# Gated cross attention on one core: the last tile's gate and context by column halves in turn, and its second sum of squares on DVE

## The chip, the cores and the metric

The kernel runs on one core of a Trainium2 chip. The metric is device time in microseconds. The kernel before took 174.0 us, the median of 3 runs (173.86 to 174.09).

## The reference, cut to what matters

For each of 4 batches, `x` is 512 x 512 and `ctx` is 512 x 256, all float32:

```python
memory_proj    = ctx @ W_mem.T                                # 512 x 512
attn           = softmax(x @ memory_proj.T / sqrt(512))
memory_context = attn @ memory_proj
gate  = sigmoid(concat([x, memory_context]) @ W_gate.T + b_gate)
fused = x + gate * memory_context
out   = fused * rsqrt(mean(fused * fused, axis=-1) + 1e-6) * norm_w
```

## The kernel before, in words

Every float32 product is taken as three matmuls on a high part and a remainder of each operand (`product`, lines 530 to 534: hi·hi, hi·lo, lo·hi). A batch is 4 row tiles of 128 rows by 512 columns. The attention result is kept transposed and projected to 256 rows (`ct`). Two products follow per tile. The gate is `x` times the first half of the gate weights (`gate_x`, 4 pieces of 3 matmuls) plus `ct` times a weight product made once (`gate_c`, 2 pieces of 3). The context is `ct` times `W_mem` (`context`, 2 pieces of 3, with a factor 0.5 folded in). PSUM has four banks `gate` and four banks `work`.

The elementwise part of a tile is a chain over three engines. DVE adds the bias to the gate bank (`gate_sum`, line 775). ACT takes tanh of half of it in place (`tanh`, line 418), which with the factor 0.5 above replaces the sigmoid. DVE makes (tanh + 1) times the context bank (`gated_context`, line 783). The row tile `x` is added (`fuse`: POOL at line 321 for tiles 0 to 2, DVE at line 792 for tile 3). ACT squares and sums (`square`, line 427, with a separate accumulator read). POOL adds epsilon (line 326) and takes the power -1/2 (`root`, line 330). The rows are then multiplied by the root and by `norm_w`, on DVE in one instruction (`scaled_rows`, line 798), and stored.

All engines run instruction streams in an order written out by hand and are tied by semaphores. In the last batch there is no later batch to hide behind, and the order is that of `last_epilogue`, one on ACT (lines 460 to 481) and one on DVE (lines 831 to 859), with `finish_last_rows` on POOL. The last tile's columns are cut in two pieces there: `LAST_PIECES` has five entries, tiles 0, 1 and 2 whole and tile 3 as columns 0 to 255 (piece 3) and 256 to 511 (piece 4). On PE the gate of tile 3 is made over all 512 columns, and its context follows in two halves:

```python
gate_x(b, 3)
for e in range(KE):
    gate_c(b, 3, e)
for i in range(3, len(LAST_PIECES)):
    for e in range(KE):
        last_context(b, i, e)
```

Tile 2 is weighted by `norm_w` on DVE (line 840) and scaled by the root on ACT (line 471). Tile 3 is weighted whole on DVE (line 850), the two partial means are added on DVE (line 853), POOL takes the root, and then DVE scales piece 3 (line 858, stored by SP at line 287) while ACT scales piece 4 (line 478, stored from ACT's own queue at line 481).

Of the kernel before, what the change touches and what calls it, by code (L numbers as in the profile page):

```python
# [28 lines left out]
P = 128  # L29
# [3 lines left out]
def bass_gated_cross_attention(  # L33
# [23 lines left out]
    DVE_FUSED = TN - POOL_FUSED  # L57

# [5 lines left out]
    with ExitStack() as stack:  # L64
# [59 lines left out]
        context_bank = [work[2], work[3], work[0], work[1]]  # L124
        last_context_bank = [work[0], work[1], work[2], work[3], work[1]]
# [81 lines left out]
        def _(sp):  # L207
# [77 lines left out]
            n, cols = LAST_PIECES[3]  # L285
            sp.wait_ge(rows_done, TN * b + 3)
            sp.dma_start(out[b, n * P:(n + 1) * P, cols], rows[:, n, cols]).then_inc(stored[3], 16)
# [5 lines left out]
        def _(pool):  # L293
# [49 lines left out]
            def finish_last_rows(b):  # L343

                fuse(b, 0)
                for n in range(TN - 1):
                    if n + 1 < POOL_FUSED:
                        fuse(b, n + 1)
                    mean_and_eps(b, n)
                    pool.wait_ge(eps_done, TN * b + n + 1)  # L350
                    root(n, n)
                mean_and_eps(b, TN - 1)
                pool.wait_ge(halves_done, 1)
                root(TN - 1, TN)
# [21 lines left out]
        def _(act):  # L376
# [44 lines left out]
            def square(b, i):  # L421
                n, cols = pieces(b)[i]
                if i < POOL_FUSED:
                    act.wait_ge(pool_fused_done, POOL_FUSED * b + i + 1)
                else:
                    act.wait_ge(fused_done, DVE_FUSED * b + i - POOL_FUSED + 1)
                nc.scalar.activation(v[:, n % 2, cols], rows[:, n, cols], ACT.Square, scale=SCALE,  # L427
                                     accum_out=mean_sq[:, i:i + 1]).then_inc(mean_done, 1)
# [31 lines left out]
            def last_epilogue(b):  # L460
                tanh(b, 0)
                tanh(b, 1)
                square(b, 0)
                tanh(b, 2)
                square(b, 1)
                square(b, 2)
                tanh(b, 3)
                tanh(b, 4)
                act.wait_ge(weighted_done, 1)
                act.wait_ge(rstd_done, TN * b + 3)  # L470
                nc.scalar.activation(rows[:, 2, :], z[:, 0, :], ACT.Copy, scale=rstd[:, 2:3])\
                    .then_inc(act_rows_done, 1)
                square(b, 3)
                square(b, 4)
                n, cols = LAST_PIECES[TN]
                act.wait_ge(weighted_done, 2)
                act.wait_ge(rstd_done, TN * (b + 1))
                nc.scalar.activation(rows[:, n, cols], z[:, 1, cols], ACT.Copy, scale=rstd[:, n:n + 1])\
                    .then_inc(act_rows_done, 1)
                act.wait_ge(act_rows_done, 2)  # L480
                act.dma_start(out[b, n * P:(n + 1) * P, cols], rows[:, n, cols]).then_inc(stored[TN], 16)
# [47 lines left out]
        def _(pe):  # L529
# [142 lines left out]

            def last_context(b, i, e):
# [48 lines left out]
            gate_x(b, 3)  # L722
            for e in range(KE):
                gate_c(b, 3, e)
            for i in range(3, len(LAST_PIECES)):
                for e in range(KE):
                    last_context(b, i, e)

        @block.vector
        def _(dve):  # L730
# [39 lines left out]
            def gate_sum(b, i):  # L770
                n, cols = pieces(b)[i]
                dve.wait_ge(gate_done, TN * b + n + 1)
                if n >= 2:
                    dve.wait_ge(v_done, TN * b + n - 1)
                nc.vector.tensor_tensor(z[:, n % 2, cols], gate[n][:, cols], bias[:, cols], ALU.add)\  # L775
                    .then_inc(z_done, 1)
# [10 lines left out]
            def fuse(b, i):  # L787
                n, cols = pieces(b)[i]
                if i == POOL_FUSED:
                    dve.wait_ge(x_loaded, 16 * (b + 1))  # L790
# [40 lines left out]
            def last_epilogue(b):  # L831
# [5 lines left out]
                gated_context(b, 2)  # L837
                scaled_rows(b, 0)
                dve.wait_ge(pool_fused_done, POOL_FUSED * (b + 1))
                nc.vector.tensor_tensor(z[:, 0, :], rows[:, 2, :], normw[:, :], ALU.mult).then_inc(weighted_done, 1)  # L840
                scaled_rows(b, 1)
                gate_sum(b, 3)
                gate_sum(b, 4)
                gated_context(b, 3)
                fuse(b, 3)
                gated_context(b, 4)
                fuse(b, 4)
                n = TN - 1
                dve.wait_ge(fused_done, DVE_FUSED * b + 2)
                nc.vector.tensor_tensor(z[:, 1, :], rows[:, n, :], normw[:, :], ALU.mult).then_inc(weighted_done, 1)  # L850
                dve.wait_ge(eps_done, TN * b + TN)
                dve.wait_ge(mean_done, TN * b + TN + 1)
                nc.vector.tensor_tensor(mean_eps[:, TN:TN + 1], mean_sq[:, TN:TN + 1], mean_eps[:, n:n + 1],  # L853
                                        ALU.add).then_inc(halves_done, 1)
                _, cols = LAST_PIECES[n]
                dve.wait_ge(weighted_done, 2)
                dve.wait_ge(rstd_done, TN * (b + 1))
                nc.vector.tensor_scalar(rows[:, n, cols], z[:, 1, cols], rstd[:, n:n + 1], None, ALU.mult)\
                    .then_inc(rows_done, 1)
# [94 lines left out]
```

## Time and profile before

| what | value |
|---|---|
| median of 3 runs | 174.0 us |
| the profiled execution | 174.01 us |
| its span | 171.9 us |
| mean granted TensorE clock | 0.994 |
| PE busy | 164.6 us, 96% |
| DVE busy | 97.3 us, 57% |
| ACT busy | 78.2 us, 45% |
| POOL busy | 71.6 us, 42% |

The span is the time from the first to the last record of the profiled execution; what the execution took beyond it is 174.01 - 171.9 = 2.11 us. Busy shares are means over the whole kernel. In a timeline row the first number is the start in us from the span's start, the second the duration in us; a bracket at the end gives how long the engine had sat idle and what released it. Where two instructions follow each other without a wait, the records overlap a little, so the distance of two starts is shorter than a duration.

### The profile page before, as it was taken

Reading aid. Unit: us, or ns where it says so; the run is one execution under the profiler, and the core shown is the slowest. Engines: PE = TensorE matmul, PEld = TensorE weight load, DVE = VectorE, ACT = ScalarE, POOL = GpSimd, SP = SyncE. Lnnn points to the kernel's source line nnn. Section 1 sums busy time; section 2 is a strip of 40 time slices with the busy share of each in tenths; the row PEclk is TensorE's granted clock in tenths of the full one; section 3 lists DMA queues with packets and bytes.
Section 4 is the critical chain, followed back from the end, with each engine's and each line's share of the span. In section 5 each row is a group of like instructions: output and inputs, shape, how many; then the busy total and the mean of one; then the engine's idle time right before and its main releaser. Section 6 shows DMA issues by size and latency. Waiting matters only on the chain.

```text
span 171.9 us, 2085 instructions
## 1 busy us (share of the span) xinstructions
PE 164.6 (96%) x728; PEld 134.3 (78%) x728; DVE 97.3 (57%) x171; ACT 78.2 (45%) x165; POOL 71.6 (42%) x80
## 2 busy tenths in 40 slices
PE   7999999999999999999999999999999999999950
PEld 2688888888888888888888888888888888888850
DVE  0687475623269969111379969011289878025782
ACT  2577746833742278014741477015160573114542
POOL 1000911972950298703940498505000593003941
PEclk9999999999999999999999999999999999999997
DMA  2999898063316864390302865430004766610033
GB/s 89 327 374 409 293 236 350 0 244 122 121 37 254 217 231 154 103 332 28 122 0 69 214 208 205 161 126 0 0 0 108 180 205 244 180 64 0 6 134 110
DMA packets 12923, 26.88 MB, mean 156 GB/s; under 512 B 1264, under 2 KB 5104, under 8 KB 12528
## 3 DMA queue, kind: packets, MB, share of 16 engines
q1 hardware_dynamic: 12768, 26.61, 46.9%
q8 instruction: 6, 0.10, 0.3%
q10 hardware_dynamic: 144, 0.13, 0.2%
q14 instruction: 5, 0.04, 0.1%
HBM read 19.40 MB, written 7.34 MB: 156 GB/s over the span
## 4 chain that ended last, share of the span: by engine, by line
PE 91%; POOL 3%; DVE 1%; issue 1%; ACT 1%; POOLq 0%; DVEq 0%; ACTq 0%
PE work L534 15%; PE work L532 15%; PE work L533 15%; PE gate L534 12%; PE gate L532 12%; PE gate L533 12%; PE gate L685 3%; POOL rows L321 1%; PE work L551 1%; PE gate L568 1%; PE work L556 1%; PE gate L572 1%; PE gate L577 1%; PE work L561 1%; PE work L627 1%
## 5 line engine op out<-in xcount | busy, mean ns | idle before, releaser
L321 POOL TENSOR_TENSOR rows<-v,rows 128x512 f32<-128x512 f32 x12 | 15.5, 1294 | 47.5 <-DVE v L783 47.4
L733 DVE TENSOR_TENSOR ct_lo<-work,ct_hi 128x512 fp32r<-128x512 f32 x8 | 5.5, 692 | 30.3 <-ACT ct_hi L458 30.3
L532 PE MATMUL gate<-wg_hi,xt_hi 128*128 128x512 f32 x56 | 21.9, 391 | 0.0
L534 PE MATMUL gate<-wg_hi,xt_lo 128*128 128x512 f32 x56 | 21.8, 389 | 0.0
L533 PE MATMUL gate<-wg_lo,xt_hi 128*128 128x512 f32 x56 | 21.8, 389 | 0.0
L303 POOL TENSOR_TENSOR ctxt_lo<-ctxt_raw,ctxt_hi 128x512 fp32r<-128x512 f32 x8 | 13.8, 1750 | 17.1 <-ACT ctxt_hi L395 17.1
L458 ACT ACTIVATE ct_hi<-work 128x512 fp32r<-128x512 f32 x8 | 4.8, 598 | 33.2 <-PE work L534 33.2
L418 ACT ACTIVATE z<-z 128x512 f32<-128x512 f32 (+1 forms) x17 | 10.0, 601 | 19.8 <-DVE z L775 19.8
L303 POOL TENSOR_TENSOR ctx_lo<-ctx_raw,ctx_hi 128x512 fp32r<-128x512 f32 x8 | 10.1, 1289 | 20.5 <-ACT ctx_hi L404 20.5
L303 POOL TENSOR_TENSOR xt_lo<-xt_raw,xt_hi 128x512 fp32r<-128x512 f32 x12 | 15.2, 1298 | 7.2 <-ACT xt_hi L413 7.0
L441 ACT ACTIVATE prob<-work,neg_max 128x512 f32<-128x512 f32 x16 | 11.0, 689 | 12.7 <-DVE neg_max L760 12.7
L783 DVE SCALAR_TENSOR_TENSOR v<-z,work 128x512 f32<-128x512 f32 (+1 forms) x17 | 11.1, 655 | 6.3 <-ACT z L418 6.0
L427 ACT ACTIVATE v<-rows 128x512 f32<-128x512 f32 (+1 forms) x17 | 10.3, 604 | 9.4 <-POOL rows L321 8.7
L760 DVE TENSOR_REDUCE neg_max<-work 128x1 f32<-128x512 f32 x16 | 11.0, 692 | 5.9 <-PE work L534 5.6
L330 POOL TENSOR_TENSOR rstd<-mean_eps,minus_half 128x1 f32<-128x1 f32 x16 | 12.8, 800 | 2.0 <-DVE mean_eps L853 0.8
L804 DVE SCALAR_TENSOR_TENSOR xw_lo<-work,xw_hi 128x512 fp32r<-128x512 f32 x8 | 5.4, 691 | 13.2 <-ACT xw_hi L436 13.2
L533 PE MATMUL work<-wmt_lo,ct_hi 128*128 128x512 f32 (+1 forms) x34 | 12.8, 376 | 0.0
L534 PE MATMUL work<-wmt_hi,ct_lo 128*128 128x512 f32 (+1 forms) x34 | 12.8, 376 | 0.0
L532 PE MATMUL work<-wmt_hi,ct_hi 128*128 128x512 f32 (+1 forms) x34 | 12.8, 376 | 0.0
L532 PE MATMUL work<-ctxt_hi,xw_hi 128*128 128x512 f32 x32 | 12.4, 389 | 0.0
L533 PE MATMUL work<-ctxt_lo,xw_hi 128*128 128x512 f32 x32 | 12.4, 389 | 0.0
L534 PE MATMUL work<-ctxt_hi,xw_lo 128*128 128x512 f32 x32 | 12.4, 389 | 0.0
(95 smaller groups left out, 391.2 us busy)
## 6 DMA issues: line engine op xcount, KB each, us to landing
rows<-x_dram SPq DMA_DIRECT2D x4, 1024.0 KB, 5.6
out_dram<-rows SPq DMA_DIRECT2D x15, 256.0 KB, 2.1
xt_raw<-x_t_dram SPq DMA_DIRECT2D x3, 1024.0 KB, 4.8
blocks<-raw_then_blocks SPq DMA_DIRECT2D x24, 128.0 KB, 2.3
raw_then_blocks<-blocks SPq DMA_DIRECT2D x6, 512.0 KB, 4.3
ctxt_raw<-ctx_t_dram SPq DMA_DIRECT2D x4, 512.0 KB, 4.1
ctx_raw<-ctx_dram SPq DMA_DIRECT2D x4, 512.0 KB, 5.8
xt_raw<-x_t_dram SPq DMA_DIRECT2D x4, 256.0 KB, 5.3
```

The lines of the kernel that those rows point to most:

```text
L303: nc.gpsimd.tensor_tensor(lo, raw, hi.bitcast(F32), ALU.subtract).then_inc(ready, slices)
L321: nc.gpsimd.tensor_tensor(rows[:, n, cols], v[:, n % 2, cols], rows[:, n, cols], ALU.add)\
L330: nc.gpsimd.tensor_tensor(rstd[:, n:n + 1], mean_eps[:, i:i + 1], minus_half[:, :], ALU.pow).then_inc(rstd_done, 1)
L418: nc.scalar.activation(z[:, n % 2, cols], z[:, n % 2, cols], ACT.Tanh, scale=0.5)\
L427: nc.scalar.activation(v[:, n % 2, cols], rows[:, n, cols], ACT.Square, scale=SCALE, accum_out=mean_sq[:, i:i + 1]).then_inc(mean_done, 1)
L441: nc.scalar.activation(prob[:, n, :], tile_bank[n][:, :], ACT.Exp, bias=neg_max[:, n:n + 1], accum_out=row_sum[:, n:n + 1]).then_inc(exp_d ...
L532: nc.tensor.matmul(bank, w_hi, m_hi, start=start, stop=False)
L533: nc.tensor.matmul(bank, w_hi, m_lo, start=False, stop=False)
L534: return nc.tensor.matmul(bank, w_lo, m_hi, start=False, stop=stop)
L733: nc.vector.tensor_tensor(lo, whole, hi.bitcast(F32), ALU.subtract).then_inc(done, 1)
L760: nc.vector.tensor_reduce(neg_max[:, n:n + 1], tile_bank[n][:, :], AX.X, ALU.max, negate=True)\
L783: nc.vector.scalar_tensor_tensor(out=v[:, n % 2, cols], in0=z[:, n % 2, cols], scalar=1.0, in1=(last_context_bank if b == B - 1 else conte ...
```

## The change

It touches only the last batch, from the third tile on. On PE the tile 3 is made as gate of piece 3, context of piece 3, gate of piece 4, context of piece 4; the gate of piece 4 goes to the bank `gate[0]`, which tile 0 left. Tile 2 is fused on DVE and no longer on POOL (`LAST_POOL_FUSED = 2`). On DVE the orders of the steps are new. The sum of squares of piece 4 is one DVE instruction, `tensor_tensor_reduce`, whose initial value is the mean of piece 3 with epsilon; it takes the place of ACT's square of piece 4 and of the sum of the two halves. Piece 3 is weighted on DVE and scaled and stored by ACT; piece 4 is weighted and scaled by DVE in one instruction and stored by SP.

```diff
+    LAST_POOL_FUSED = 2
+        last_gate_bank = [gate[0], gate[1], gate[2], gate[3], gate[0]]
 # SP, the end
-            n, cols = LAST_PIECES[3]
+            n, cols = LAST_PIECES[TN]
             sp.wait_ge(rows_done, TN * b + 3)
-            ...then_inc(stored[3], 16)
+            ...then_inc(stored[TN], 16)
 # POOL, finish_last_rows
-                    if n + 1 < POOL_FUSED:
+                    if n + 1 < LAST_POOL_FUSED:
 # ACT, last_epilogue
                 square(b, 2)
                 tanh(b, 3)
-                tanh(b, 4)
                 act.wait_ge(weighted_done, 1)
                 act.wait_ge(rstd_done, TN * b + 3)
                 nc.scalar.activation(rows[:, 2, :], z[:, 0, :], ACT.Copy, scale=rstd[:, 2:3])\
                     .then_inc(act_rows_done, 1)
+                tanh(b, 4)
                 square(b, 3)
-                square(b, 4)
-                n, cols = LAST_PIECES[TN]
+                n, cols = LAST_PIECES[TN - 1]
 # PE
+            def last_gate(b, i):
+                n, cols = LAST_PIECES[i]
+                ns = slice(n * P, (n + 1) * P)
+                if i == TN - 1:
+                    pe.wait_ge(z_done, TN * b)
+                else:
+                    pe.wait_ge(z_done, TN * b + 1)
+                for k in range(KD):
+                    product(last_gate_bank[i][:, cols], xt_hi[:, b % 2, k, ns], xt_lo[:, b % 2, k, ns],
+                            wg1_hi[:, k, cols], wg1_lo[:, k, cols], k == 0, False)
+                for e in range(KE):
+                    last = product(last_gate_bank[i][:, cols], ct_hi[:, e, ns], ct_lo[:, e, ns],
+                                   wgm_hi[:, e, cols], wgm_lo[:, e, cols], False, e == KE - 1)
+                last.then_inc(gate_done, 1)
-            gate_x(b, 3)
-            for e in range(KE):
-                gate_c(b, 3, e)
-            for i in range(3, len(LAST_PIECES)):
+            for i in range(TN - 1, len(LAST_PIECES)):
+                last_gate(b, i)
                 for e in range(KE):
                     last_context(b, i, e)
 # DVE, last_epilogue
                 gated_context(b, 2)
+                fuse(b, 2)
                 scaled_rows(b, 0)
-                dve.wait_ge(pool_fused_done, POOL_FUSED * (b + 1))
-                nc.vector.tensor_tensor(z[:, 0, :], rows[:, 2, :], normw[:, :], ALU.mult).then_inc(weighted_done, 1)
                 scaled_rows(b, 1)
                 gate_sum(b, 3)
-                gate_sum(b, 4)
+                dve.wait_ge(fused_done, DVE_FUSED * b + 1)
+                nc.vector.tensor_tensor(z[:, 0, :], rows[:, 2, :], normw[:, :], ALU.mult).then_inc(weighted_done, 1)
                 gated_context(b, 3)
                 fuse(b, 3)
+                gate_sum(b, 4)
+                n, cols = LAST_PIECES[TN - 1]
+                dve.wait_ge(fused_done, DVE_FUSED * b + 2)
+                nc.vector.tensor_tensor(z[:, 1, cols], rows[:, n, cols], normw[:, cols], ALU.mult)\
+                    .then_inc(weighted_done, 1)
                 gated_context(b, 4)
                 fuse(b, 4)
-                n = TN - 1
-                dve.wait_ge(fused_done, DVE_FUSED * b + 2)
-                nc.vector.tensor_tensor(z[:, 1, :], rows[:, n, :], normw[:, :], ALU.mult).then_inc(weighted_done, 1)
+                n, cols = LAST_PIECES[TN]
+                dve.wait_ge(fused_done, DVE_FUSED * b + 3)
                 dve.wait_ge(eps_done, TN * b + TN)
-                dve.wait_ge(mean_done, TN * b + TN + 1)
-                nc.vector.tensor_tensor(mean_eps[:, TN:TN + 1], mean_sq[:, TN:TN + 1], mean_eps[:, n:n + 1],
-                                        ALU.add).then_inc(halves_done, 1)
-                _, cols = LAST_PIECES[n]
-                dve.wait_ge(weighted_done, 2)
-                dve.wait_ge(rstd_done, TN * (b + 1))
-                nc.vector.tensor_scalar(rows[:, n, cols], z[:, 1, cols], rstd[:, n:n + 1], None, ALU.mult)\
-                    .then_inc(rows_done, 1)
+                nc.vector.tensor_tensor_reduce(out=v[:, 1, cols], in0=rows[:, n, cols], in1=rows[:, n, cols],
+                                               scale=1.0 / D, scalar=mean_eps[:, n:n + 1], op0=ALU.mult, op1=ALU.add,
+                                               accum_out=mean_eps[:, TN:TN + 1]).then_inc(halves_done, 1)
+                scaled_rows(b, TN)
```

The rest of the diff renames counts (`gate_sum` waits for `gate_done` by piece, `square` and `fuse` use `LAST_POOL_FUSED` in the last batch) and swaps the semaphores of the two last stores.

## Rows read from the trace of the kernel before

**Rows 1.** Chain that ended last, two of its steps: start, us, engine, output, line.
```profile
161.22 1.26 POOL rows L321
...
164.74 0.43 DVE z L775
```
**Rows 2.** Timeline of PE, last tile: start, us, engine, line, operation, tiles, count.
```profile
160.16 0.39 PE L532 MATMUL gate<-wg_hi,xt_hi 128*128 128x512 f32 x1
...
164.24 0.28 PE L532 MATMUL work<-wmt_hi,ct_hi 128*128 128x256 f32 x1
...
165.55 0.28 PE L534 MATMUL work<-wmt_hi,ct_lo 128*128 128x256 f32 x1
```
**Rows 3.** Timeline of DVE, the last batch's end.
```profile
160.43 0.69 DVE L783 SCALAR_TENSOR_TENSOR v<-z,work 128x512 f32<-128x512 f32 x1 [0.74 <-ACT z L418]
161.26 1.78 DVE L798 SCALAR_TENSOR_TENSOR rows<-rows,rstd,normw 128x512 f32<-128x512 f32 x1
...
164.07 0.75 DVE L798 SCALAR_TENSOR_TENSOR rows<-rows,rstd,normw 128x512 f32<-128x512 f32 x1 [0.44 <-POOL rstd L330]
164.74 0.75 DVE L775 TENSOR_TENSOR z<-gate,bias 128x256 f32<-128x256 f32 x2
165.64 0.42 DVE L783 SCALAR_TENSOR_TENSOR v<-z,work 128x256 f32<-128x256 f32 x1 [0.15 <-ACT z L418]
166.17 0.43 DVE L792 TENSOR_TENSOR rows<-v,rows 128x256 f32<-128x256 f32 x1
...
166.96 0.42 DVE L792 TENSOR_TENSOR rows<-v,rows 128x256 f32<-128x256 f32 x1
167.42 0.69 DVE L850 TENSOR_TENSOR z<-rows,normw 128x512 f32<-128x512 f32 x1
168.03 0.16 DVE L853 TENSOR_TENSOR mean_eps<-mean_sq,mean_eps 128x1 f32<-128x1 f32 x1
168.92 0.35 DVE L858 TENSOR_SCALAR rows<-z,rstd 128x256 f32<-128x256 f32 x1 [0.73 <-POOL rstd L330]
```
**Rows 4.** Timeline of POOL, the last batch's end.
```profile
160.68 0.55 POOL L330 TENSOR_TENSOR rstd<-mean_eps,minus_half 128x1 f32<-128x1 f32 x1
...
163.16 0.88 POOL L330 TENSOR_TENSOR rstd<-mean_eps,minus_half 128x1 f32<-128x1 f32 x1
...
167.22 0.22 POOL L326 TENSOR_TENSOR mean_eps<-mean_sq,eps 128x1 f32<-128x1 f32 x1 [1.98 <-ACT v L427]
168.27 0.55 POOL L330 TENSOR_TENSOR rstd<-mean_eps,minus_half 128x1 f32<-128x1 f32 x1 [0.84 <-DVE mean_eps L853]
```
**Rows 5.** Timeline of ACT, the last batch's end.
```profile
161.02 0.19 ACT L427 ACTIVATION_READ_ACCUMULATOR v<-rows 128x1 f32 x1
...
165.19 0.75 ACT L418 ACTIVATE z<-z 128x256 f32<-128x256 f32 x2 [1.95 <-DVE z L775]
165.85 0.70 ACT L471 ACTIVATE rows<-z,rstd 128x512 f32<-128x512 f32 x1
...
168.91 0.51 ACT L478 ACTIVATE rows<-z,rstd 128x256 f32<-128x256 f32 x1 [0.98 <-POOL rstd L330]
```
**Rows 6.** Timeline of DVE, first batch's epilogue: the same operations on whole tiles.
```profile
62.84 0.69 DVE L783 SCALAR_TENSOR_TENSOR v<-z,work 128x512 f32<-128x512 f32 x1 [0.64 <-ACT z L418]
63.63 0.69 DVE L792 TENSOR_TENSOR rows<-v,rows 128x512 f32<-128x512 f32 x1
64.24 0.75 DVE L798 SCALAR_TENSOR_TENSOR rows<-rows,rstd,normw 128x512 f32<-128x512 f32 x1
```
**Rows 7.** Timeline of POOL beside it.
```profile
63.80 0.94 POOL L330 TENSOR_TENSOR rstd<-mean_eps,minus_half 128x1 f32<-128x1 f32 x1
64.71 0.33 POOL L326 TENSOR_TENSOR mean_eps<-mean_sq,eps 128x1 f32<-128x1 f32 x1
```
**Rows 8.** Timeline of the queues of SP and ACT, the last two stores.
```profile
169.31 0.33 SPq L287 DMA_DIRECT2D out_dram<-rows  x1
...
169.45 0.37 ACTq L481 DMA_DIRECT2D out_dram<-rows  x1
```

More of the change, by code:

```diff
@@ L284, in _ @@
             sp.dma_start(out[b, 2 * P:3 * P, :], rows[:, 2, :]).then_inc(stored[2], 16)
-            n, cols = LAST_PIECES[3]
+            n, cols = LAST_PIECES[TN]
             sp.wait_ge(rows_done, TN * b + 3)
-            sp.dma_start(out[b, n * P:(n + 1) * P, cols], rows[:, n, cols]).then_inc(stored[3], 16)
+            sp.dma_start(out[b, n * P:(n + 1) * P, cols], rows[:, n, cols]).then_inc(stored[TN], 16)
             for i in range(TN):
@@ L422, in square @@
                 n, cols = pieces(b)[i]
-                if i < POOL_FUSED:
+                on_pool = LAST_POOL_FUSED if b == B - 1 else POOL_FUSED
+                if i < on_pool:
                     act.wait_ge(pool_fused_done, POOL_FUSED * b + i + 1)
                 else:
-                    act.wait_ge(fused_done, DVE_FUSED * b + i - POOL_FUSED + 1)
+                    act.wait_ge(fused_done, DVE_FUSED * b + i - on_pool + 1)
                 nc.scalar.activation(v[:, n % 2, cols], rows[:, n, cols], ACT.Square, scale=SCALE,
@@ L480, in last_epilogue @@
                 act.wait_ge(act_rows_done, 2)
-                act.dma_start(out[b, n * P:(n + 1) * P, cols], rows[:, n, cols]).then_inc(stored[TN], 16)
+                act.dma_start(out[b, n * P:(n + 1) * P, cols], rows[:, n, cols]).then_inc(stored[TN - 1], 16)
             ctxt_first_parts(0)
@@ L771, in gate_sum @@
                 n, cols = pieces(b)[i]
-                dve.wait_ge(gate_done, TN * b + n + 1)
+                dve.wait_ge(gate_done, TN * b + i + 1)
                 if n >= 2:
                     dve.wait_ge(v_done, TN * b + n - 1)
-                nc.vector.tensor_tensor(z[:, n % 2, cols], gate[n][:, cols], bias[:, cols], ALU.add)\
+                bank = last_gate_bank[i] if b == B - 1 else gate[n]
+                nc.vector.tensor_tensor(z[:, n % 2, cols], bank[:, cols], bias[:, cols], ALU.add)\
                     .then_inc(z_done, 1)
@@ L788, in fuse @@
                 n, cols = pieces(b)[i]
-                if i == POOL_FUSED:
+                if i == (LAST_POOL_FUSED if b == B - 1 else POOL_FUSED):
                     dve.wait_ge(x_loaded, 16 * (b + 1))
```

## The prediction
> **What bounds the kernel now.** I read three views. The shares of the page come first: PE is busy 96% of the span, so until its last matmul the order on PE sets the time, and the change leaves everything before 160.16 us as it is. The chain of waits comes second. From 161.22 us it leaves PE and runs through POOL: the fuse of tile 2, then the small operations that give tile 1's root, and only then the gate sum of piece 3 at 164.74 [rows 1]. The timelines of the tail come third and show why. The last gate matmul started one pitch before 164.24, at 164.01, and ended at about 164.40 [rows 2], but DVE stood before `scaled_rows` of tile 1, which waited for POOL's root and ran from 164.07 [rows 3, 4]. From 164.74 the elementwise chain of two half tiles is serial: sum, tanh, gated context and fuse twice, then the weighting, the sum of the two means, POOL's root, and the scaling and store. The last matmul ends at 165.55 + 0.28 = 165.83, the last instruction of the root starts at 168.27, the last store is issued at 169.45 [rows 2, 4, 8], and the span ends 2.45 us after that. So what counts is when POOL's last root can start.
>
> **Pitches and prices that I use.** A 128x256 matmul follows the one before in (165.55 - 164.24) / 11 = 0.119 us; the 18 whole-width ones take (164.24 - 160.16) / 18 = 0.227 [rows 2]. On DVE a half-width operation takes 0.42 and the next may start 0.33 to 0.34 after it; a whole-width one takes 0.69 and passes on after 0.61, with the root as a pointer 0.75 and 0.67 [rows 3, 6]. A fuse behind the gated context on which it depends starts 0.53 after it at half width (165.64 to 166.17) and 0.79 at whole width (62.84 to 63.63); another dependent pair took 0.46 (166.96 to 167.42) [rows 3, 6]. A half-width tanh costs 0.45 from the gate sum's end to the next step: 0.03 and 0.42 [rows 3, 5]. POOL and DVE get in each other's way when both read two SBUF operands: `scaled_rows` of tile 0 took 1.78 and not 0.75 while POOL fused tile 2 (until 162.48) [rows 1, 3], and a root that began inside DVE's fuse took 0.94 and not 0.55, ending 0.42 after that fuse did [rows 6, 7]. A small addition inside such an operation ends 0.05 after it (64.24 + 0.75 against 64.71 + 0.33) [rows 6, 7]. The gate sum, with one operand in PSUM, held POOL up nowhere I looked.
>
> **PE's order.** Removed: 18 matmuls of 512 columns and 12 of 256. Added: 2 x 18 gate and 12 context matmuls of 256, 48 in all. From 160.16 the last starts 47 x 0.119 later, at 165.75, and ends at 166.03: 0.2 us more PE work than before. But the gate of piece 3 is ready after 17 pitches, at 160.16 + 2.02 + 0.28 = 162.46 (before, 164.40), its context at 163.2, the gate of piece 4 after 41 pitches at 165.32, its context at 166.03. The two waits on the gate banks are long satisfied: all gate sums of the batch before and that of tile 0 are done. So this work moves 1.9 us of the elementwise chain under the matmuls and exposes 0.2.
>
> **DVE's queue, step by step.** (1) Gated context of tile 2 starts at 160.43 as before. (2) The added fuse starts 0.79 later, 161.22, and ends at 161.91. POOL's fuse of this tile, 1.26 in the chain [rows 1], is gone, and with it the hold-up of 1.78 - 0.75 = 1.03. (3) `scaled_rows` 0 starts 0.61 on, 161.83, and ends at 162.58. (4) On POOL the addition for tile 1 arrives at about 161.29 (161.02 + 0.19 [rows 5], and 0.08 to the next engine), inside the new fuse, and ends at 161.96; the root starts at 162.03 inside `scaled_rows` 0 and ends 0.42 after it, 163.0. (5) `scaled_rows` 1 waits for that root: 163.03 to 163.78, that is 1.04 us earlier than before. (6) Gate sum 3 at 163.70, no longer limited by PE. (7) The weighting of tile 2 at 164.03 (0.69). Beside it ACT's tanh of piece 3 runs from 164.15 to 164.57. (8) Gated context 3 at 164.64, fuse 3 at 165.17. (9) Gate sum 4 is next in the queue, at 165.51. PE had it ready at 165.35, so DVE's queue and not PE is late here, by 0.16. It ends at 165.93. (10) Tanh 4 from 165.96 to 166.38; in its shadow DVE weights piece 3 (165.85 to 166.27), so that costs nothing; without the tanh as cover it would cost 0.34. (11) Gated context 4 at 166.41 (context ready at 166.03), fuse 4 at 166.94, against 166.96 before. Up to here the net gain is 0.02: PE's earlier first half is nearly all spent on the fuse, the rows and the weighting that now stand before gate sum 4.
>
> **The end of the chain.** Before: from fuse 4, 0.46 to the whole-width weighting, 0.61 to the sum of the means, 0.16 of it and 0.08 to the root's start [rows 3, 4]: 1.31. After: 0.46, the multiply-and-sum, 0.08. Its duration stands in no row. From below it is the half-width two-operand product without a pointer, 0.42 [rows 3]. From above it is 0.42 plus a second pass over 256 elements, 0.69 - 0.42 = 0.27 [rows 3, 6], and an accumulator read like ACT's, 0.19 [rows 5]: 0.88. I take 0.48, the half-width product plus what the root's pointer adds to a whole one (0.75 - 0.69 = 0.06), since the pointer of the initial value is the only thing the operands show; the ends are kept for the range. That gives 1.02, 0.29 less than before, and the root starts at 166.94 + 1.02 = 167.96 in place of 168.27.
>
> The Trainium skill ("Vector Engine (DVE) Microarchitecture Reference", section Points that are easy to get wrong) warns that the scalar-tensor-tensor shape with two SBUF sources that are not bf16 runs at half throughput. In this case's trace that rule does not hold for the plain operation: `scaled_rows`, with two such sources, takes 0.75 against 0.69 for the plain product [rows 6]. It may hold for one that sums; that is rival A below.
>
> **What else must be in time.** The multiply-and-sum also waits for piece 3's mean with epsilon. ACT squares piece 3 after tanh 4: 166.29 to about 166.79 with the accumulator read, POOL adds epsilon from 166.87 in 0.22 [rows 4, 5], or, held by fuse 4 (166.94 to 167.36), until 167.41. The multiply-and-sum is due at 167.40: it costs nothing to 0.05. ACT's scaled copy of tile 2 now stands ahead of tanh 4. It needs the weighting (164.72) and tile 2's root. Tile 2's mean is there at about 162.7; POOL gets to it at 163.0, just as `scaled_rows` 1 begins, so its root comes at 164.2 or, if the addition is held, at 165.1. The copy takes 0.70 [rows 5], so it ends by 165.87, before 165.96. That is tight, and rival C.
>
> **After the root** ACT's copy and store are what they were (0.09 + 0.51 + 0.03). DVE's last operation is now 0.42 + 0.06 = 0.48 and not 0.35 [rows 3], so SP's store is issued within 0.01 of ACT's, where it was 0.14 ahead [rows 8]. If the two then share the transfer to the end this costs between -0.05 and +0.15; I take 0, as they overlapped nearly whole before.
>
> **Sum.** -0.02 - 0.29 = -0.31 us on the profiled execution's 174.01, which is the median (174.0) to 0.01: 173.7 us.
>
> **Rivals.**
> A: the multiply-and-sum runs at half rate or as two instructions: +0.19 to +0.40, so 173.9 to 174.1, say 173.95. For it: it alone writes both a stream and a sum. Against it: DVE's other forms all cost one element per step.
> B: DVE's queue isn't late, because POOL's small operations slip between DVE's; gate sum 4 starts at 165.35, the multiply-and-sum takes 0.42, and the time is 173.7 - 0.16 - 0.06 = 173.5. Against it: every root of the trace that met a two-operand DVE instruction took 0.88 or more [rows 4, 7].
> C, slower than before: ACT's queue is held by tile 2's root. If the addition of tile 2 is held past `scaled_rows` 1 and by the weighting too, it ends at 164.77, the root starts at 164.84, meets fuse 3 (165.17 to 165.59) and ends at 166.0. The copy then runs to 166.73 and tanh 4 starts at 166.76, 0.80 late: 173.7 + 0.8 = 174.5. It costs from a root later than about 165.2, and the kernel is slower than before from about 165.5. For it: DVE's SBUF operations stand nearly back to back from 161.2 to 164.7. Against it: a root that starts before 164.72 is out by 165.15.
>
> **How the numbers follow.** Forecast 0.50 (173.5 to 173.85), A 0.17, B 0.18, C 0.15. A measurement of this kernel can tell about 0.2% from no change, 0.35 us, so faster means below 173.65 and slower above 174.35. B and half of the forecast's case (0.24) lie below: 0.42. The rest of the forecast (0.26) and nearly all of A (0.16) are the same: 0.42. C and a tail of A: 0.16. The range leaves out most of C and a little beyond B: 173.35 to 174.2.
>
> **What would show it.** Gate sum 4 within 0.15 of 165.5 and released by nothing on PE; `scaled_rows` 0 at 0.75; tile 1's root at 163.0; the multiply-and-sum at 0.42 to 0.55; POOL's last root at 167.9 to 168.0; both last stores issued at 169.15. I am wrong if tanh 4 waits behind the copy of tile 2, if the multiply-and-sum takes over 0.7, or if the span ends more than 2.6 us after the last issue.

## The result and the profile after

The changed kernel took 173.26 us (median of 6 runs, 172.94 to 173.48) against 173.94 for the kernel before (6 runs, 173.68 to 174.09). The ratio is 0.9965 with a 95% interval of 0.9953 to 0.9977, so it is faster by 0.61 us (0.40 to 0.82); the medians differ by 0.68. I had forecast 173.7 with a range of 173.35 to 174.2: the direction was right, the gain was twice the forecast, and the time lies 0.09 us below the range.

| | before | after |
|---|---|---|
| profiled execution | 174.01 us | 172.94 us |
| its span | 171.87 | 171.15 |
| time beyond the span | 2.14 | 1.79 |

The page of a profile rounds the span to 0.1 us, which is too coarse here; the 2.11 us of the kernel before were worked out from it. The view by windows gives its end to 0.01. Its last stretch, from 160 us to the end, before and then after (bounds, length, busy time of each engine, clock, DMA share, GB/s):

```profile
160.00:171.87 11.87, 5.83 (x32) 4.88 (x30) 7.21 (x13) 4.69 (x13) 5.76 (x10) 0.92 0.25 90
160.00:171.15 11.15, 5.65 (x48) 5.45 (x46) 7.00 (x15) 3.92 (x10) 4.21 (x9) 0.91 0.27 96
```

The timeline of DVE in the changed kernel, last tiles (columns as in [rows 3]):

```profile
160.01 0.69 DVE L799 SCALAR_TENSOR_TENSOR v<-z,work 128x512 f32<-128x512 f32 x1 [0.74 <-ACT z L420]
160.80 0.69 DVE L808 TENSOR_TENSOR rows<-v,rows 128x512 f32<-128x512 f32 x1
161.41 0.74 DVE L814 SCALAR_TENSOR_TENSOR rows<-rows,rstd,normw 128x512 f32<-128x512 f32 x1
162.60 0.75 DVE L814 SCALAR_TENSOR_TENSOR rows<-rows,rstd,normw 128x512 f32<-128x512 f32 x1 [0.44 <-POOL rstd L332]
163.27 0.42 DVE L791 TENSOR_TENSOR z<-gate,bias 128x256 f32<-128x256 f32 x1
163.60 0.68 DVE L859 TENSOR_TENSOR z<-rows,normw 128x512 f32<-128x512 f32 x1
164.20 0.42 DVE L799 SCALAR_TENSOR_TENSOR v<-z,work 128x256 f32<-128x256 f32 x1
164.65 0.42 DVE L808 TENSOR_TENSOR rows<-v,rows 128x256 f32<-128x256 f32 x1
165.00 0.42 DVE L791 TENSOR_TENSOR z<-gate,bias 128x256 f32<-128x256 f32 x1
165.33 0.41 DVE L865 TENSOR_TENSOR z<-rows,normw 128x256 f32<-128x256 f32 x1
165.90 0.42 DVE L799 SCALAR_TENSOR_TENSOR v<-z,work 128x256 f32<-128x256 f32 x1 [0.15 <-ACT z L420]
166.35 0.45 DVE L808 TENSOR_TENSOR rows<-v,rows 128x256 f32<-128x256 f32 x1
166.84 0.48 DVE L872 CUSTOM_DVE_ANT_0 v<-rows,mean_eps 128x256 f32<-128x256 f32 x1
167.25 0.08 DVE L872 DVE_READ_ACCUMULATOR2_ANT mean_eps<- 128x1 f32 x1
168.00 0.48 DVE L814 SCALAR_TENSOR_TENSOR rows<-rows,rstd,normw 128x256 f32<-128x256 f32 x1 [0.67 <-POOL rstd L332]
```

The whole list stands 0.42 us earlier than before already in its first row (160.01 against 160.43 [rows 3]), ahead of anything that the change touches. So I count everything in the tail from the start of gated context 2, DVE's first row here, and call that point G. The row's 1.78 us `scaled_rows` of before [rows 3] is gone (0.74 at 161.41), gate sum 3 starts at G + 3.26 in place of G + 4.31, and gate sum 4 (165.00) has no bracket: DVE did not wait for it. The multiply-and-sum is recorded as two instructions, 0.48 and 0.08.

The timelines of POOL and of ACT's and SP's queues in the same kernel:

```profile
160.87 0.67 POOL L328 TENSOR_TENSOR mean_eps<-mean_sq,eps 128x1 f32<-128x1 f32 x1
161.62 0.94 POOL L332 TENSOR_TENSOR rstd<-mean_eps,minus_half 128x1 f32<-128x1 f32 x1
...
167.41 0.55 POOL L332 TENSOR_TENSOR rstd<-mean_eps,minus_half 128x1 f32<-128x1 f32 x1 [0.88 <-DVE mean_eps L872]
```
```profile
164.32 0.72 ACT L473 ACTIVATE rows<-z,rstd 128x512 f32<-128x512 f32 x1 [0.18 <-DVE z L859]
165.45 0.42 ACT L420 ACTIVATE z<-z 128x256 f32<-128x256 f32 x1 [0.40 <-DVE z L791]
...
168.60 0.37 ACTq L483 DMA_DIRECT2D out_dram<-rows  x1
```
```profile
168.51 0.33 SPq L289 DMA_DIRECT2D out_dram<-rows  x1
```

POOL's two small operations for tile 1 take 0.67 and 0.94 inside DVE's two-operand instructions, as foreseen. The last root starts at G + 7.40, before at G + 7.84 [rows 3, 4]: 0.44 earlier. The last store is issued at G + 8.59, before at G + 9.02 [rows 8]: 0.43. The span ends at G + 11.14 against G + 11.44: 0.30. The two profiled executions differ by 1.07 us: 0.42 ahead of G, 0.30 in the tail and 0.35 beyond the span. The tail does not account for 0.61, and that was the question for the experiments.

### The profile page after: what moved, and what is told of

Same layout as the page of the kernel before. It is cut to its first block, busy times and chain, and to the rows that moved or that the text cites. A ratio compares the mean times of both kernels' runs of the same rounds, so it can differ in the third digit from the quotient of the medians.

```text
span 171.1 us, 2119 instructions
## 1 busy us (share of the span) xinstructions
PE 164.5 (96%) x746; PEld 134.9 (79%) x746; DVE 97.2 (57%) x173; ACT 77.7 (45%) x163; POOL 70.6 (41%) x79
## 4 chain that ended last, share of the span: by engine, by line
PE 96%; ACT 1%; issue 1%; DVE 0%; POOLq 0%; POOL 0%; ACTq 0%
PE work L536 16%; PE work L535 16%; PE work L534 16%; PE gate L536 13%; PE gate L535 13%; PE gate L534 13%; PE gate L702 3%; PE work L553 1%; PE work L563 1%; PE work L558 1%; PE gate L579 1%; PE gate L574 1%; PE gate L570 1%; PE work L629 1%; POOLq L65 0%
## 5 line engine op out<-in xcount | busy, mean ns | idle before, releaser
L323 POOL TENSOR_TENSOR rows<-v,rows 128x512 f32<-128x512 f32 x11 | 14.3, 1296 | 47.5 <-DVE v L799 47.4
L534 PE MATMUL gate<-wg_hi,xt_hi 128*128 128x512 f32 (+1 forms) x60 | 22.6, 377 | 0.0
L536 PE MATMUL gate<-wg_hi,xt_lo 128*128 128x512 f32 (+1 forms) x60 | 22.5, 375 | 0.0
L535 PE MATMUL gate<-wg_lo,xt_hi 128*128 128x512 f32 (+1 forms) x60 | 22.5, 375 | 0.0
L535 PEld LDWEIGHTS gate<-wg_lo,xt_hi 128*128 128x128 f32 x60 | 11.3, 188 | 2.1
L534 PEld LDWEIGHTS gate<-wg_hi,xt_hi 128*128 128x128 f32 x60 | 11.3, 188 | 2.0
L536 PEld LDWEIGHTS gate<-wg_hi,xt_lo 128*128 128x128 f32 x60 | 11.3, 188 | 2.0
L534 PE MATMUL gate<-wgm_hi,ct_hi 128*128 128x512 f32 (+1 forms) x34 | 12.8, 377 | 0.0
L535 PE MATMUL gate<-wgm_lo,ct_hi 128*128 128x512 f32 (+1 forms) x34 | 12.8, 377 | 0.0
L536 PE MATMUL gate<-wgm_hi,ct_lo 128*128 128x512 f32 (+1 forms) x34 | 12.8, 377 | 0.0
```

The lines of the kernel that those rows point to most:

```text
L323: nc.gpsimd.tensor_tensor(rows[:, n, cols], v[:, n % 2, cols], rows[:, n, cols], ALU.add)\
L534: nc.tensor.matmul(bank, w_hi, m_hi, start=start, stop=False)
L535: nc.tensor.matmul(bank, w_hi, m_lo, start=False, stop=False)
L536: return nc.tensor.matmul(bank, w_lo, m_hi, start=False, stop=stop)
```

## The experiments

All runs of a kernel list their time and their span. Their difference, the time beyond the span, scatters by some 0.05 us only, far less than the time itself, although these spans are listed to 0.1 us. In the table the means are over the runs of each kernel, and "root" is the start of POOL's last root after G in the profiled execution. The kernel before ran beside each group (29, 29, 29, 21 and 8 runs, means 173.86 to 174.03, beyond the span 2.11 to 2.14); the table has its first group. Its mean span was 171.72 beside e1 to e4, 171.79 beside e5 to e8, 171.88 beside e9 to e11, 171.82 beside e12 to e14 and 171.91 beside e15 and e16, and differences of spans below are taken within a group.

| kernel | n | ratio (95%) | span | beyond | root | ACT records |
|---|---|---|---|---|---|---|
| before | 29 | 1 | 171.72 | 2.14 | 7.84 | 165 |
| e1, the change | 5 | 0.9962 (0.9950 to 0.9974) | 171.50 | 1.76 | 7.40 | 163 |
| e2, square on ACT | 11 | 1.0001 (0.9991 to 1.0011) | 171.75 | 2.14 | 7.71 | 165 |
| e3, whole gate | 11 | 0.9999 (0.9991 to 1.0008) | 172.11 | 1.78 | 8.15 | 163 |
| e4, PE's order alone | 12 | 1.0012 (1.0000 to 1.0023) | 171.99 | 2.13 | 7.92 | 165 |
| e5, unused sum | 11 | 1.0000 (0.9991 to 1.0008) | 171.82 | 2.12 | 7.87 | 165 |
| e6, unused product | 12 | 1.0017 (1.0008 to 1.0026) | 172.17 | 2.12 | 7.90 | 165 |
| e7, fuse 2 on POOL | 12 | 1.0003 (0.9993 to 1.0012) | 172.22 | 1.79 | 8.20 | 163 |
| e8, cut at 320 | 5 | 0.9952 (0.9940 to 0.9964) | 171.36 | 1.79 | 7.66 | 163 |
| e9, ACT +2 at the end | 12 | 0.9979 (0.9969 to 0.9988) | 171.47 | 2.12 | 7.40 | 165 |
| e10, ACT +2 early | 12 | 0.9977 (0.9967 to 0.9988) | 171.45 | 2.12 | 7.39 | 165 |
| e11, before, square gone | 12 | 0.9988 (0.9977 to 0.9998) | 171.93 | 1.81 | 7.86 | 163 |
| e12, ACT +1 | 9 | 0.9965 (0.9955 to 0.9975) | 171.38 | 2.00 | 7.40 | 164 |
| e13, ACT +4 | 7 | 0.9959 (0.9947 to 0.9972) | 171.41 | 1.81 | 7.39 | 167 |
| e14, ACT +12 | 10 | 0.9967 (0.9954 to 0.9981) | 171.56 | 1.79 | 7.40 | 175 |
| e15, ACT +3 | 5 | 0.9966 (0.9942 to 0.9989) | 171.46 | 1.95 | 7.40 | 166 |
| e16, ACT +6 | 4 | 0.9958 (0.9939 to 0.9978) | 171.40 | 1.77 to 2.07 | 7.40 | 169 |

**e1, the change again.** 

> The changed kernel again. Counting from the first gate matmul of tile 3 to the start of the last root, the kernel before took 8.11 us and the changed one 7.67; the span ended 0.38 earlier by that count, but the medians differ by 0.68. Theory R (the rest is the run: the first weight transfers landed earlier in the profiled execution): the tail shows 7.67 again, and the time over more rounds is 0.4 to 0.5 us below the kernel before. Rival O (something outside the tail changed too, in the part of the time beyond the span, 2.11 us before and 1.84 after): the difference stays at 0.6 to 0.7 and the time beyond the span is again 0.3 less.

The tail showed 7.40 from G again, the ratio stayed, and the time beyond the span was 1.76 against 2.14. Theory R fell and rival O stood. Against 29 runs of the kernel before, the span is shorter by 0.22 and the rest by 0.37. The span's part is a little smaller than the tail's 0.30, by less than what the opening scatters from run to run (last section). In the kernels below that hold the whole change and differ on ACT alone (e9, e10, e12 to e16) it is 0.26 to 0.51.

**e2, the second square back on ACT.**

```diff
-                nc.vector.tensor_tensor_reduce(out=v[:, 1, cols], ...).then_inc(halves_done, 1)
+                dve.wait_ge(mean_done, TN * b + TN + 1)
+                nc.vector.tensor_tensor(mean_eps[:, TN:TN + 1], mean_sq[:, TN:TN + 1], mean_eps[:, n:n + 1],
+                                        ALU.add).then_inc(halves_done, 1)
 # ACT
                 square(b, 3)
+                square(b, 4)
```

> The changed kernel with the second sum of squares back on ACT and the sum of the two halves back on DVE. Theory (0.48 us of multiply-and-sum replace a square with accumulator read and a one-column sum on two engines): fuse 4 ends at 7.06 after the first gate matmul, the square starts at 7.10, its accumulator is read by 7.60, the sum on DVE ends at 7.80, the root starts at 7.88, so +0.21 us against the changed kernel. Rival (the custom instruction also changes what lies beyond the span): the time beyond the span goes back to 2.1 as well, and the sum is +0.5. Rival (the multiply-and-sum gives nothing, only the weighting of half the columns did): +-0.1.

The profile shows the two engines in turn. DVE and then ACT in e2's timeline:

```profile
166.82 0.45 DVE L809 TENSOR_TENSOR rows<-v,rows 128x256 f32<-128x256 f32 x1
167.95 0.16 DVE L874 TENSOR_TENSOR mean_eps<-mean_sq,mean_eps 128x1 f32<-128x1 f32 x1 [0.67 <-ACT v L430]
```
```profile
167.31 0.42 ACT L430 ACTIVATE v<-rows 128x256 f32<-128x256 f32 x1 [0.57 <-DVE rows L809]
167.63 0.19 ACT L430 ACTIVATION_READ_ACCUMULATOR v<-rows 128x1 f32 x1
```

From fuse 4 to the root's start it takes 1.37 us here and 1.06 with the multiply-and-sum. The root is 0.31 later than in the change, 0.10 more than expected. The square starts 0.04 after fuse 4's end, as I had it; the hand-over from ACT's accumulator read (its end 167.82) to DVE's sum takes 0.13, where I had put 0.04, and that is the difference. The kernel as a whole lost all of its gain (ratio 1.0001), which the tail's 0.31 cannot do; the other half is the time beyond the span, back at 2.14. So the multiply-and-sum is worth 0.31 in the tail, and something that comes and goes with it 0.36 beyond the span.

**e3, the gate of tile 3 in one piece.**

```diff
+            gate_x(b, 3)
+            for e in range(KE):
+                gate_c(b, 3, e)
             for i in range(TN - 1, len(LAST_PIECES)):
-                last_gate(b, i)
 # DVE, gate_sum: waits for gate_done by tile and reads the bank gate[n]
```

> The changed kernel with the gate of tile 3 over all 512 columns, then the two context halves, as in the kernel before. Theory (the early first half carries the change): gate ready 4.25 after the first gate matmul, gate sum 3 at 4.28, then DVE in its order: weighting of tile 2 at 4.61, gated context 3 at 5.22, fuse 3 at 5.67, gate sum 4 at 6.02, gated context 4 at 6.92, fuse 4 at 7.37, multiply-and-sum at 7.86, root at 8.43: +0.76 us against the changed kernel, so slower than the kernel before by about 0.3. Rival (the gain comes from the end of the chain alone, as my prediction had it: 0.02 of 0.31 from the order on PE): +0.0 to +0.2 against the changed kernel.

The root started at G + 8.15, 0.75 later than in the change. DVE's timeline shows the new wait:

```profile
162.88 0.75 DVE L816 SCALAR_TENSOR_TENSOR rows<-rows,rstd,normw 128x512 f32<-128x512 f32 x1 [0.44 <-POOL rstd L332]
164.30 0.42 DVE L793 TENSOR_TENSOR z<-gate,bias 128x256 f32<-128x256 f32 x1 [0.67 <-PE gate L536]
```

Gate sum 3 is released by PE, 0.67 after DVE was free, and from there DVE's queue runs as in the change, later by the same amount. In time e3 equals the kernel before (0.9999): 0.39 longer in its span and 0.35 shorter beyond it.

**e4, PE's order alone**, in the kernel before; only `last_gate` and the bank of gate sum 4 were taken over. 

> The kernel before with the order on PE alone changed (gate and context of tile 3 by halves in turn); the orders on DVE, ACT and POOL are as before. Theory: gate sum 3 still starts at 4.58 after the first gate matmul, behind scaled rows 1 and POOL's root; gate sum 4 waits for PE until 5.19 and holds gated context 3 behind it; root at 8.15 against 8.11: +0.0 to +0.1 us against the kernel before. Rival (PE's order is the gain by itself): -0.3 or more against the kernel before.

The root started at G + 7.92, 0.08 later, as expected. PE's order is worth nothing alone and 0.75 within DVE's new order. The time came out 0.0012 above the kernel before (0.0 to 0.0023), more than 0.08 us; the span's mean is 0.27 longer, and where the rest of that lies was not settled (the profiled execution was the fastest of the twelve).

**e5 and e6, an unused DVE instruction in the kernel before**, in DVE's idle time before the last batch.

```diff
+            nc.vector.tensor_tensor_reduce(out=spare[:, :], in0=normw[:, 0:256], in1=normw[:, 0:256], scale=1.0,
+                                           scalar=0.0, op0=ALU.mult, op1=ALU.add, accum_out=spare_sum[:, :])   # e5
+            nc.vector.tensor_tensor(spare[:, :], normw[:, 0:256], normw[:, 0:256], ALU.mult)                   # e6
             for e in range(KE):
                 ct_remainder(B - 1, e)
```

> The kernel before with one multiply-and-sum more on DVE, over 256 columns of norm_w into a spare tile that nobody reads, in DVE's 4.6 us of idle time before the last batch's context remainders. Theory P (a program that holds this instruction at all has a shorter time beyond the span, by 0.36 us, wherever it stands): the span stays at the kernel before's 171.7, the time beyond it falls from 2.14 to 1.78, so -0.36 us in all. Rival E (it is the end of the program that is shorter, because the last sum and its order on DVE are other ones): beyond the span 2.14, +-0.0 in all. The gap between the two is 0.36, ten times the scatter of the time beyond the span.

> The same with a plain product of 256 columns in place of the multiply-and-sum. Theory P: it is the multiply-and-sum that matters, so 2.14 beyond the span and +-0.0 in all. Rival L (any added DVE instruction, or another length of the program, shifts the time beyond the span): 1.78 beyond it.

Beyond the span both had 2.12. Theory P fell: holding the instruction does nothing there. Rival L fell with it, for DVE's stream. e6 brought a miss of another kind: the unused product, with 4.2 us of idle time behind it on DVE, made the span 0.37 longer over 12 runs (ratio 1.0017), while the unused sum, a longer instruction, made it 0.03 longer. The trace of e6 shows a place. ACT's row and then DVE's in e6, tile 1 of the last batch, and last the same DVE row in e5:

```profile
157.88 0.63 ACT L420 ACTIVATE z<-z 128x512 f32<-128x512 f32 x1 [1.41 <-DVE z L777]
```
```profile
157.16 0.69 DVE L777 TENSOR_TENSOR z<-gate,bias 128x512 f32<-128x512 f32 x1
158.96 0.69 DVE L785 SCALAR_TENSOR_TENSOR v<-z,work 128x512 f32<-128x512 f32 x1 [1.11 <-ACT z L420]
```
```profile
158.54 0.69 DVE L785 SCALAR_TENSOR_TENSOR v<-z,work 128x512 f32<-128x512 f32 x1 [0.75 <-ACT z L420]
```

Tanh is done at 158.51 and gated context 1 starts 0.45 later; in e5 the same pair has 0.09 (157.82 + 0.63 to 158.54), and DVE's idle time is 0.75 there and 1.11 here. DVE stood 0.36 us in front of an instruction whose releaser was done, one instruction position off from the kernel that does not stall. The instruction's other input was there too: the last matmul of this context ended at 158.48. No packet of the queues that bring instructions moves during the stall either; the next one starts in the stretch 159.5 to 160.0. So a shift of DVE's stream can go with as much as the change gains, in the span this time. What held it the trace does not name, and whether all twelve runs have this stall is not known: it is the slowest of them that was profiled.

**e7, tile 2 fused on POOL again.**

```diff
-    LAST_POOL_FUSED = 2
+    LAST_POOL_FUSED = 3
 # DVE
-                fuse(b, 2)
-                dve.wait_ge(fused_done, DVE_FUSED * b + 1)
+                dve.wait_ge(pool_fused_done, POOL_FUSED * (b + 1))
```

> The changed kernel with tile 2 fused on POOL as before. Counting from the start of gated context 2: scaled rows 0 is held by POOL's fuse again (1.78 and not 0.75), tile 1's root comes at 3.28, scaled rows 1 starts at 3.31 in place of 2.59, and all of DVE's queue behind it moves with it: the last root starts at 8.12 in place of 7.40, so +0.7 us against the changed kernel. Rival (PE is the bound at gate sum 4 and DVE has slack, so the place of this fuse is nearly free): +0.0 to +0.2.

```profile
160.19 0.69 DVE L799 SCALAR_TENSOR_TENSOR v<-z,work 128x512 f32<-128x512 f32 x1 [0.74 <-ACT z L420]
161.03 1.77 DVE L814 SCALAR_TENSOR_TENSOR rows<-rows,rstd,normw 128x512 f32<-128x512 f32 x1
163.51 0.75 DVE L814 SCALAR_TENSOR_TENSOR rows<-rows,rstd,normw 128x512 f32<-128x512 f32 x1 [0.71 <-POOL rstd L332]
```

These rows of DVE's timeline show the mechanism: 1.77 us for an instruction of 0.75 while POOL fuses, and `scaled_rows` 1 at G + 3.32 in place of G + 2.59. The root came at G + 8.20, 0.80 later than in the change, against 0.72 expected. DVE pays 0.6 us for the fuse and gets back 1.03 of hold-up and an earlier root of tile 1.

**e8, the cut at column 320.**

```diff
-    LAST_PIECES = ... (TN - 1, slice(0, D // 2)), (TN - 1, slice(D // 2, D))]
+    LAST_PIECES = ... (TN - 1, slice(0, 320)), (TN - 1, slice(320, D))]
 # DVE
-                scaled_rows(b, 1)
                 gate_sum(b, 3)
+                scaled_rows(b, 1)
```

> The changed kernel with the last tile cut at column 320 in place of 256, and gate sum 3 ahead of scaled rows 1 on DVE (it uses 0.4 us of idle time there). Theory (DVE's queue and PE's second gate are both late by the same at gate sum 4, and behind it the chain is serial in the width of piece 4): gate sum 4 starts 0.12 later, the five steps behind it save 0.067 each, so the last root starts 0.21 earlier, 7.19 after gated context 2; ACT's copy of piece 3 costs 0.05 of it: -0.16 us against the changed kernel. Rival (DVE's queue before gate sum 4 grows by what the end saves): +-0.05.

A miss: the root came at G + 7.66, 0.26 later than in the change, not 0.21 earlier. PE's timeline and DVE's say why:

```profile
162.12 0.31 PE L534 MATMUL gate<-wgm_hi,ct_hi 128*128 128x320 f32 x1
162.26 0.31 PE L535 MATMUL gate<-wgm_lo,ct_hi 128*128 128x320 f32 x1
...
164.87 0.27 PE L535 MATMUL gate<-wgm_lo,ct_hi 128*128 128x192 f32 x1
164.98 0.28 PE L536 MATMUL gate<-wgm_hi,ct_lo 128*128 128x192 f32 x1
```
```profile
165.62 0.36 DVE L791 TENSOR_TENSOR z<-gate,bias 128x192 f32<-128x192 f32 x1 [0.19 <-PE gate L536]
...
167.35 0.42 DVE L872 CUSTOM_DVE_ANT_0 v<-rows,mean_eps 128x192 f32<-128x192 f32 x1 [0.19 <-POOL mean_eps L328]
```

A matmul of 320 columns takes a pitch of 0.147, one of 192 still takes 0.111 where I had counted 0.09; 256 take 0.119. The narrow ones save next to nothing, so the second gate ended 0.47 later than in the change (G + 5.39 against G + 4.92), PE became the bound of gate sum 4, and that started 0.44 later, where I had expected 0.12. Then the mean of the wider piece 3 was late too. In time e8 can't be told from the change (0.9952 against 0.9962, intervals overlapping), so it is no better kernel that I could show.

**e9, e10 and e11, ACT's stream.** The change took two records from ACT, the square of piece 4 and its accumulator read. e9 and e10 give them back to the changed kernel as work that nobody uses, at the end or early; e11 takes them from the kernel before, whose last sum of squares then leaves out piece 4.

```diff
+                act.wait_ge(fused_done, DVE_FUSED * b + 3)                                     # e9, behind square(b, 3)
+                nc.scalar.activation(spare[:, :], normw[:, 256:512], ACT.Square, scale=SCALE,
+                                     accum_out=mean_sq[:, 4:5]).then_inc(mean_done, 1)
-                square(b, 4)                                                                   # e11, kernel before
```

> The changed kernel with one more ACT instruction that nobody uses, in the place of the square that the change took away (256 columns of norm_w squared into a spare tile, with its accumulator read and the same wait), while ACT waits for the root. Theory A (the time beyond the span, 1.78 us in the changed kernel and its variants and 2.14 in the kernel before, goes with what ACT's stream holds: the five kernels with 163 recorded ACT instructions have 1.78, the four with 165 have 2.14): beyond the span 2.14, so +0.36 us against the changed kernel, and the span the same. Rival D (it goes with DVE's last instructions, a sum by itself in place of a one-column addition): 1.78, +0.0.

> The same unused ACT instruction, but in ACT's idle 6 us before the last batch's context parts, far from the end. Theory A1 (the length of ACT's stream decides): beyond the span 2.14. Rival A2 (what ACT does at the end decides): 1.78. Rival D: 1.78.

> The kernel before without ACT's square of piece 4 (the mean then counts piece 3's sum alone, twice in a way); everything else as before, and no multiply-and-sum anywhere. In the tail the one-column sum on DVE waited for the weighting and not for the square, so the root starts at 7.84 after gated context 2 as before. Theory A: beyond the span 1.78, so -0.36 us against the kernel before at an unchanged span. Rival D: 2.14, +-0.0.

Beyond the span: 2.12, 2.12 and 1.81. e9 and e10 hold the whole tail gain (roots at G + 7.40 and G + 7.39) and are 0.40 and 0.42 us faster than the kernel before; e11 has the old tail (G + 7.86), a span 0.05 longer and 0.30 less beyond it. Two records in ACT's stream, at either of the two places, move the end of the program by 0.30 to 0.35. Theory A1 held against A2 and D. The pages' rows for the engines, e9, then e11, with the count of ACT's records:

```profile
PE 165.0 (96%) x746; PEld 135.4 (79%) x746; DVE 97.1 (57%) x173; ACT 78.2 (46%) x165; POOL 70.4 (41%) x79
```
```profile
PE 164.7 (96%) x728; PEld 134.5 (78%) x728; DVE 97.2 (57%) x171; ACT 77.4 (45%) x163; POOL 71.7 (42%) x80
```

**e12 to e16, other lengths of ACT's stream**, all in the changed kernel: unused squares or copies of 128 columns in the place of e10.

> The changed kernel with one plain ACT copy of 128 columns into a spare tile in ACT's idle time before the last context parts, with no accumulator and no wait: 164 recorded ACT instructions, between 163 (1.78 us beyond the span) and 165 (2.12). Theory S (a step at some length of ACT's stream): either 1.78 or 2.12, nothing between. Rival T (each instruction costs its share): 1.95.

> The changed kernel with two unused squares of 128 columns with their accumulator reads in the same place: 167 recorded ACT instructions. Theory S: 2.12, as with 165. Rival T: 2.12 + 0.34 = 2.46.

> The same with six unused squares, 175 recorded ACT instructions. Theory S: 2.12, or 1.78 if the step comes back with a period of a few instructions. Rival T: above 3.5.

> The changed kernel with one unused square (two records) and one unused copy more on ACT: 166 recorded ACT instructions. Seen so far beyond the span: 163 records 1.78, 164 2.00, 165 2.12, 167 1.81, 175 1.78. Theory H (one place that the end of ACT's stream must not hit): 166 lies inside it, 1.9 to 2.1. Theory M (it comes back every few instructions; a period of 4 fits all five): between the values of 165 and 167, 1.8 to 2.1; this run alone does not tell them apart.

> The changed kernel with three unused squares more on ACT, 169 recorded instructions. Theory M (period of 4 records): the value of 165, 2.12. Theory H (one place only): the value of 167 and 175, 1.78 to 1.81.

| ACT records | 163 | 164 | 165 | 166 | 167 | 169 | 175 |
|---|---|---|---|---|---|---|---|
| us beyond the span | 1.78 | 2.00 | 2.12 | 1.95 | 1.81 | 1.77, 2.00, 2.02, 2.07 | 1.79 |

A price per instruction (T) is out: twelve more records cost nothing. A single step (S) is out: 167 is back at the value of 163. A single bad place (H) is out as well, since three of four runs at 169 lie at 2.0 or above. A period of 4 (M) fits all but the one run of 1.77 at 169 and the somewhat low rest there. What I can say is that the time beyond the span goes up and down with the length of ACT's stream within 0.35 us, and that two records less happened to move it from the top to the bottom. What in the chip does this was not found. The pages of the profiles list the packets that bring instructions, and the kernels at 1.8 us (the change, e11) and at 2.1 us (before, e9, e10) have the same in the span: 6 with 0.10 MB on queue 8 and 5 with 0.04 MB on queue 14. Only e14 moves one more near its end, inside the span, and e16 one behind its span. So a further block of instructions is not what makes the end of 165 records longer than that of 163.

The Trainium skill ("Runtime: NRT & Kernel Launch", section Instruction fetch mechanics) describes instruction memory that is refilled in blocks of 16 KiB, 256 instructions, mostly hidden; no run here shows that this is the cause, and a pattern that returns within some four records speaks against blocks of that size.

## Why the prediction was wrong

**The step that failed: what lies beyond the span.** I made the sum in the span and added it to 174.01, which took the 2.11 us beyond the span (2.14 with the span to 0.01) as fixed, without a reason given. They became 1.79 in the profiled execution, and 0.37 less in the mean of e1's runs, somewhat more than the tail gave. With 0.35 off, the forecast would have been 173.35, the lower edge of the range. It comes with the change, which takes two records from ACT's stream, but not from the new order: e11 has it without the order, e9 and e10 have the order without it. What in the chip joins the two stays open.

**The tail: 0.31 predicted, 0.30 measured, and that is luck.** Three of its terms were off, by +0.17, -0.04 and -0.14 us, and they cancel. They follow in turn.

**Gain up to fuse 4: 0.02 predicted, 0.19 measured.** Fuse 4 starts at G + 6.34; I had G + 6.51, before it was 6.53 [rows 3]. Up to gated context 3 I was within 0.02 (G + 4.19 against 4.21). The error is the fuse behind a gated context, for which I took 0.53 from the pair at 165.64 and 166.17 [rows 3]; here it is 0.45 both times (164.20 to 164.65, 165.90 to 166.35), and that is 0.16 of the 0.17. The kernel before already had a second pair at this price, its fuse 4, which I passed over:

```profile
166.51 0.41 DVE L783 SCALAR_TENSOR_TENSOR v<-z,work 128x256 f32<-128x256 f32 x1
166.96 0.42 DVE L792 TENSOR_TENSOR rows<-v,rows 128x256 f32<-128x256 f32 x1
```

What the code has different is a wait: the first fuse on DVE of a batch also waits for `x_loaded`. Before, that was fuse 3; now it is fuse 2, whose 0.79 (160.01 to 160.80) I had right. In e7, where it is fuse 3 again, the pair has 0.52:

```profile
165.11 0.41 DVE L799 SCALAR_TENSOR_TENSOR v<-z,work 128x256 f32<-128x256 f32 x1
165.63 0.43 DVE L808 TENSOR_TENSOR rows<-v,rows 128x256 f32<-128x256 f32 x1
```

By these pairs a second wait that was satisfied long ago costs 0.07 to 0.08 us where it stands on the path. No run took the wait away by itself, so this is argued and not shown.

**Gate sum 4.** Forecast at G + 5.08, found at G + 4.99 with no wait, so DVE's queue sets it. PE's last gate matmul ends at 164.93, only 0.07 earlier: the two are nearly level, not 0.16 apart.

```profile
164.65 0.28 PE L536 MATMUL gate<-wgm_hi,ct_lo 128*128 128x256 f32 x1
```

**From fuse 4 to the root: 0.29 predicted, 0.25 measured.** 1.06 us in place of 1.31. The multiply-and-sum starts 0.49 behind the fuse, takes 0.48 as I had it, and adds an accumulator read that ends at 167.33, 0.49 after its start. e2 shows that with the square on ACT this stretch would be 1.37, longer than the 1.31 of before, because the square, the sum and their hand-overs are then bare.

**After the root: 0 predicted, 0.14 lost.** I had given this term a range of -0.05 to +0.15 and taken 0. The span ends 3.74 after the root's start against 3.60, and 2.55 after the last store's issue against 2.42. The two stores are now issued 0.09 apart, before 0.14. In e8 the same distance is 2.41, and e8 has the new stores but 0.21 apart (and of 320 and 192 columns), so the nearness of the two is the likely cause; no run changed it alone.

**The rivals.** A (half rate, or two instructions) did not happen at its price: there are two records, but the first takes 0.48, not 0.69, and the second ends 0.49 after the first one's start. It had been the Trainium skill's rule on two SBUF sources ("Vector Engine (DVE) Microarchitecture Reference", section Points that are easy to get wrong); by that rule the instruction would have taken about 0.75, an estimate from the whole-width product's 0.69 and 0.06 for the pointer. B was near in its result, with PE and DVE nearly level at gate sum 4, but not in its reason: POOL's small operations did not slip between DVE's (0.67 and 0.94 us), and the sum took 0.48. C did not happen: ACT's copy of tile 2 started at 164.32 and tanh 4 at 165.45, 0.40 after ACT was free.

## What to carry to other kernels

When an edit is worth a few tenths of a microsecond, read the span and the time beyond it apart in every run, and count from an event just ahead of the change: here about half of a gain of 0.61 was order (0.30 by the tail) and half an effect of 0.35 that two unused records on ACT took away again. Test such an edit against a kernel with the same number of instructions per engine, or give and take unused ones. Edits of order must be tried together: PE's new order cost 0.08 alone and carried 0.75 once DVE's queue was ready for it.

## What the runs showed of the hardware

The time beyond the span goes with the length of ACT's stream, in the kernels run here between 1.76 and 2.14 us with 163 to 175 records, up and down, and not with DVE's (171 to 173 records at 2.11 to 2.14; 171 to 173 at 1.76 to 1.81 as well).

A matmul of 192 columns is hardly cheaper than one of 256: pitches of 0.227, 0.147, 0.119 and 0.111 us for 512, 320, 256 and 192 columns, each with its own weight load. From 512 to 256 the pitch falls by 0.042 per 100 columns, from 256 to 192 by 0.013.

The profiled executions differ before G: it stands between 159.76 (e4) and 160.95 (e6), and 0.36 of e6's is its own stall. In the kernel before, from the first matmul behind the opening block (16.92 us) to G it is 143.51 us, and in the changed kernel, from 16.50, also 143.51. So the 0.42 us by which the changed kernel's profiled execution is ahead at G were made in the first 17 us, where the first loads land, and are no gain of the change.
